# Turning the probabilities of a causal attention layer with VectorE and 16 SBUF transfers instead of TensorE

## The edit

The 20 transposes on TensorE, their bank and their five evictions are gone. VectorE turns the blocks of 32x32 within a unit's probabilities in two instructions of 128x1280, one for each head, and 16 transfers from SBUF to SBUF (32 partitions x 2,560 bytes each, 80 KB) carry each block to its partitions: 14 are issued by SyncE, two by ScalarE behind its exponentials (in the last unit eight each). The value product goes over blocks of 128 columns, 20 in all, and one step later in the pipeline. The scores are released in two groups: the tiles 3 and 1, then 2 and 0; there are three reciprocals for a unit instead of two. The head copy moves from VectorE to ScalarE. The output products of the 8 units of a sequence add up in the freed PSUM bank, so that x is added to once for a sequence. GpSimd's order has the rotation behind the four normalisations. Of removed lines only the first of a longer block is shown.

```diff
@@ -1137,18 +1137,18 @@
         MAX_ORDER = [(3, 0), (3, 1), (1, 0), (1, 1), (2, 0), (0, 0), (2, 1), (0, 1)]
         BANK_MAXED = {(3, 0): 1, (3, 1): 2, (1, 0): 4, (1, 1): 4, (2, 0): 6, (0, 0): 6, (2, 1): 8, (0, 1): 8}
         EXP_ORDER = [(3, 0), (1, 0), (3, 1), (1, 1), (2, 0), (0, 0), (2, 1), (0, 1)]
-        TILES_RAW = {3: 1, 1: 2, 2: 2, 0: 2}
-        FILLS = [[(0, 0, t) for t in range(4)], [(1, 0, t) for t in range(4)],
-                 [(0, 1, 1), (0, 1, 2), (0, 1, 3), (0, 3, 3)], [(1, 1, 1), (1, 1, 2), (1, 1, 3), (1, 3, 3)],
-                 [(0, 2, 2), (0, 2, 3), (1, 2, 2), (1, 2, 3)]]
-        CHUNK_AT = {c: 128 * (4 * f + i) for f, fill in enumerate(FILLS) for i, c in enumerate(fill)}
+        TILES_RAW = {3: 1, 1: 1, 2: 2, 0: 2}
+        CHUNKS = 20
+        MOVES = [(i, j) for i in range(4) for j in range(4)]
+        ACT_MOVES = 2
         q_rope = [tmp_sb(f"q_rope{i}", [128, T]) for i in range(2)]
         k_rope = [tmp_sb(f"k_rope{i}", [128, T]) for i in range(2)]
         rope_part = [tmp_sb(f"rope_part{i}", [128, T]) for i in range(4)]
-        v_tok = [tmp_sb(f"v_tok{i}", [128, TB, 128]) for i in range(3)]
+        v_tok = [tmp_sb(f"v_tok{i}", [128, TB, 128]) for i in range(4)]
         soft = [tmp_sb(f"soft{i}", [128, 2, 1280]) for i in range(2)]
-        softT = tmp_sb("softT", [128, len(FILLS) * 512])
+        turned = [tmp_sb(f"turned{i}", [128, 4, CHUNKS, 32]) for i in range(2)]
+        softT = [tmp_sb(f"softT{i}", [128, 4, CHUNKS, 32]) for i in range(2)]
         neg_max = tmp_sb("neg_max", [128, 2, 8])
         exp_sum = tmp_sb("exp_sum", [128, 2, 8])
         exp_inv = tmp_sb("exp_inv", [128, 2, 8])
@@ -1184,61 +1180,52 @@
                                      start=True, stop=True)
             last.then_inc(sem("proj_raw"), 1)
-        def att_scores(pe, u):
...
+        def score_product(pe, u, hd, t):
+            row = 64 * hd
+            return pe.matmul(score_at(t, hd), q_rope[u % 2][row:row + 64, 128 * t:128 * t + 128],
+                             k_rope[u % 2][row:row + 64, 0:keys(t)], start=True, stop=True)
+        def att_scores_first(pe, u):
             pe.wait_ge(sem("roped"), 4 * u + 4)
             if u == 0:
                 pe.wait_ge(sem("ln_normed"), 20)
             else:
+                pe.wait_ge(sem("s_exp"), 8 * u - 4)
+            score_product(pe, u, 1, 1).then_inc(sem("s_shared"), 1)
+            score_product(pe, u, 0, 3)
+            score_product(pe, u, 1, 3)
+            pe.wait_ge(sem("s_shared"), u + 1)
+            score_product(pe, u, 0, 1).then_inc(sem("s_raw"), 1)
+        def att_scores_second(pe, u):
+            if u:
                 pe.wait_ge(sem("s_exp"), 8 * u)
-            product(0, 2, 0, 256)
...
+            score_product(pe, u, 0, 2)
+            score_product(pe, u, 1, 2)
+            score_product(pe, u, 0, 0)
+            score_product(pe, u, 1, 0).then_inc(sem("s_raw"), 1)
+        def att_values(pe, u):
+            pe.wait_ge(sem(f"chunks_moved{u % 2}"), 16 * len(MOVES) * (u // 2 + 1))
+            pe.wait_ge(sem("proj_read"), 3 * u + 3)
+            if u:
+                pe.wait_ge(sem("pv_read"), u)
+            for t in range(TB):
+                for jc in range(t + 1):
+                    for hd in range(2):
+                        lo, c = 64 * hd, 10 * hd + TILE_AT[t] // 128 + jc
+                        last = pe.matmul(bank[7][lo:lo + 64, 128 * t:128 * t + 128], v_tok[u % 4][:, jc, lo:lo + 64],
+                                         softT[u % 2][:, :, c, :], start=(jc == 0), stop=(jc == t))
+            last.then_inc(sem("pv_raw"), 1)
         def att_output(pe, u):
+            b, p = divmod(u, PAIRS)
             pe.wait_ge(sem("pv_read"), u + 1)
-            pe.matmul(bank[7][:, :], att_wo[:, u % PAIRS, :], head_out[u % 2][:, :], start=True, stop=True) \
+            if p == 0 and b:
+                pe.wait_ge(sem("pair_added"), 2 * b)
+            pe.matmul(bank[6][:, :], att_wo[:, p, :], head_out[u % 2][:, :], start=(p == 0), stop=(p == PAIRS - 1)) \
               .then_inc(sem("att_out"), 1)
         def norm4_pe(pe):
@@ -1260,42 +1247,45 @@
             ln_variance(pe, 4, 3)
         def att_pe(pe):
-            for u in range(-2, UNITS + 1):
...
+            for s in range(-2, UNITS + 2):
+                if 0 <= s + 1 < UNITS:
+                    att_scores_second(pe, s + 1)
+                if s + 2 < UNITS:
+                    att_project(pe, s + 2, 2)
+                if 0 <= s - 2:
+                    att_output(pe, s - 2)
+                if s + 3 < UNITS:
+                    att_project(pe, s + 3, 0)
+                    att_project(pe, s + 3, 1)
+                if s + 2 < UNITS:
+                    att_scores_first(pe, s + 2)
+                if s == UNITS - 1:
                     pe.wait_ge(sem("s_exp"), 8 * UNITS)
                     ln_variance(pe, 5, 0)
-                if u == UNITS:
+                if s == UNITS:
+                    ln_variance(pe, 5, 1)
                     ln_centred(pe, 5, 2)
-                if work:
...
+                    ln_variance(pe, 5, 2)
+                if 0 <= s - 1 < UNITS:
+                    att_values(pe, s - 1)
+                if s == UNITS - 2:
                     pe.wait_ge(sem("proj_read"), 3 * UNITS)
                     ln_centred(pe, 5, 0)
-                if u == UNITS - 1:
-                    ln_variance(pe, 5, 1)
-            ln_variance(pe, 5, 2)
+                if s == UNITS - 1:
+                    ln_centred(pe, 5, 1)
+        def move(queue, u, i, j):
+            queue.dma_start(softT[u % 2][32 * j:32 * j + 32, i, :, :], turned[u % 2][32 * i:32 * i + 32, j, :, :]) \
+              .then_inc(sem(f"chunks_moved{u % 2}"), 16)
+        def att_sp(sp):
+            for u in range(UNITS):
+                sp.wait_ge(sem("p_turned"), 2 * u + 2)
+                if u >= 2:
+                    sp.wait_ge(sem("pv_raw"), B + u - 1)
+                for i, j in MOVES[ACT_MOVES:] if u + 1 < UNITS else MOVES[0::2]:
+                    move(nc.sync, u, i, j)
         def att_exp(act, u, t, hd):
             par, n = u % 2, stat_at(t, hd)
@@ -1312,69 +1302,78 @@
         def att_act(act):
-            def transposed(u, f):
...
             def values(u):
                 act.wait_ge(sem("proj_raw"), 3 * u + 3)
-                if u >= 3:
-                    act.wait_ge(sem("pv_raw"), B + u - 2)
-                nc.scalar.activation(v_tok[u % 3][:, :, :], bank[0][:, :].rearrange("p (i c) -> p i c", i=TB),
+                if u >= 4:
+                    act.wait_ge(sem("pv_raw"), B + u - 3)
+                nc.scalar.activation(v_tok[u % 4][:, :, :], bank[0][:, :].rearrange("p (i c) -> p i c", i=TB),
                                      ACT.Copy).then_inc(sem("proj_read"), 1)
             def norm(u, hd, t):
-                act.wait_ge(sem("s_inv"), 2 * u + (1 if t in (1, 3) else 2))
+                act.wait_ge(sem("s_inv"), 3 * u + (1 if t == 3 else 2 + hd))
                 n = stat_at(t, hd)
                 p = soft[u % 2][:, hd, TILE_AT[t]:TILE_AT[t] + keys(t)]
-                return nc.scalar.activation(p, p, ACT.Copy, scale=exp_inv[:, u % 2, n:n + 1])
-
-            for u in range(-2, UNITS + 1):
-                score, work = 0 <= u + 1 < UNITS, 0 <= u < UNITS
+                nc.scalar.activation(p, p, ACT.Copy, scale=exp_inv[:, u % 2, n:n + 1]).then_inc(sem("p_normed_act"), 1)
+            def heads(u):
+                act.wait_ge(sem("pv_raw"), B + u + 1)
+                if u >= 2:
+                    act.wait_ge(sem("att_out"), u - 1)
+                nc.scalar.activation(head_out[u % 2][:, :], bank[7][:, :], ACT.Copy).then_inc(sem("pv_read"), 1)
+            for s in range(-2, UNITS + 2):
+                score = 0 <= s + 1 < UNITS
+                if 0 <= s < UNITS:
+                    norm(s, 1, 3)
+                    norm(s, 1, 2)
+                if 0 <= s - 2:
+                    heads(s - 2)
                 if score:
-                    att_exp(act, u + 1, 3, 0)
-                if work:
-                    transposed(u, 0)
-                if u + 2 < UNITS:
-                    values(u + 2)
+                    att_exp(act, s + 1, 3, 0)
+                if s + 2 < UNITS:
+                    values(s + 2)
                 if score:
-                    att_exp(act, u + 1, 1, 0)
...
+                    att_exp(act, s + 1, 1, 0)
+                    att_exp(act, s + 1, 3, 1)
+                    att_exp(act, s + 1, 1, 1)
+                    norm(s + 1, 0, 3)
+                    att_exp(act, s + 1, 2, 0)
+                    att_exp(act, s + 1, 0, 0)
+                    norm(s + 1, 0, 2)
+                    att_exp(act, s + 1, 2, 1)
+                    att_exp(act, s + 1, 0, 1)
+                if 0 <= s < UNITS - 1:
+                    act.wait_ge(sem("p_turned"), 2 * s + 2)
+                    if s >= 2:
+                        act.wait_ge(sem("pv_raw"), B + s - 1)
```

(155 more changed lines are left out.)

46 lines of the change are left out of this document (removed).

## The program it belongs to

```python
    def _L2_attn_ref(x, Wq, Wk, Wv, Wo, bo):
        import jax, jax.numpy as jnp
        import numpy as np
        HEADS = 16
        DIM_HEAD = 64
        B, T, C = (4, 256, 128)

        def apply_rope(x):
            d = x.shape[-1]
            seq_len = x.shape[1]
            inv_freq = 1.0 / 10000.0 ** (jnp.arange(0, d, 2, dtype=jnp.float32) / d)
            pos = jnp.arange(seq_len, dtype=jnp.float32)
            ang = pos[:, None] * inv_freq[None, :]
            sin = jnp.sin(ang)[None]
            cos = jnp.cos(ang)[None]
            x1, x2 = (x[..., 0::2], x[..., 1::2])
            rot = jnp.stack([x1 * cos - x2 * sin, x1 * sin + x2 * cos], axis=-1)
            return rot.reshape(x.shape)
        b, t, c = x.shape
        h, d = (HEADS, DIM_HEAD)
        scale = d ** (-0.5)

        def split_heads(z):
            return z.reshape(b, t, h, d).transpose(0, 2, 1, 3).reshape(b * h, t, d)
        q = split_heads(x @ Wq)
        k = split_heads(x @ Wk)
        v = split_heads(x @ Wv)
        q = apply_rope(q)
        k = apply_rope(k)
        sim = jnp.einsum('bid,bjd->bij', q, k) * scale
        causal = jnp.tril(jnp.ones((t, t), dtype=bool))
        sim = jnp.where(causal[None], sim, -jnp.inf)
        attn = jax.nn.softmax(sim, axis=-1)
        out = jnp.einsum('bij,bjd->bid', attn, v)
        out = out.reshape(b, h, t, d).transpose(0, 2, 1, 3).reshape(b, t, h * d)
        return out @ Wo + bo
...
    h = _layernorm(x, axis=-1) * (1 + ca) + sa
    x = x + ga * _L2_attn_ref(h, L2_attn_Wq, L2_attn_Wk, L2_attn_Wv, L2_attn_Wo, L2_attn_bo)
```

## Where the time went without the edit

| what | us |
|---|---|
| median of 3 runs (lowest, highest) | 1315.16 (1312.31, 1319.93) |
| profiled execution, its own time | 1317.96 |
| its span | 1316.1 |
| busy in the span: PE, ACT, DVE, POOL | 1138.3, 887.8, 852.5, 659.1 |
| head copy of a unit, start, and that of the next unit | 601.17, 612.32 |
| first value product of the layer's attention, last | 305.4, 655.5 |

### Profiler output for the unedited kernel

How to read it: one execution, slowest core, us unless ns; L and a number is a source line. 1 busy time by engine, 2 the same in 40 slices (tenths; PEclk the granted TensorE clock), 3 DMA queues, 4 the chain that set the end, 5 groups by cost and what they waited for, 6 DMA issues and landing times.

```text
span 1316.1 us, 30612 instructions
## 1 busy us (share of the span) xinstructions
PE 1138.3 (86%) x11572; PEld 696.8 (53%) x11572; DVE 852.5 (65%) x2306; ACT 887.8 (67%) x2386; POOL 659.1 (50%) x678
## 2 busy tenths in 40 slices
PE   7884069579999999999879999996899888899988
PEld 5431069535555555555424666663566643566643
DVE  3558833367777777777463888884667735676744
ACT  3773013147887887878768788874898863888963
POOL 1012057447777777776240222223988811988820
PEclk8997559789999999999999899998999999999989
DMA  9002118410000000000030222210111100111100
GB/s 330 25 0 64 61 58 279 142 41 1 1 1 1 1 2 1 1 1 1 1 142 1 62 63 63 72 43 33 24 30 30 31 8 0 23 30 29 24 15 33
DMA packets 30336, 58.29 MB, mean 44 GB/s; under 512 B 5443, under 2 KB 17227, under 8 KB 29550
## 3 DMA queue, kind: packets, MB, share of 16 engines
q1 hardware_dynamic: 28142, 54.58, 13.3%
q0 software_dynamic: 2048, 1.74, 0.6%
HBM read 43.26 MB, written 6.55 MB: 38 GB/s over the span
## 4 chain that ended last, share of the span: by engine, by line
PE 62%; ACT 16%; DVE 11%; issue 6%; POOL 3%; DMA 2%; SPq 0%; ACTq 0%; DVEq 0%; POOLq 0%
ACT win_soft_local L1686 7%; PE bank L1234 5%; PE bank L1221 4%; PE pair L1180 4%; PE bank L1654 4%; PE bank L1635 4%; PE bank L1191 4%; PE bank L1674 3%; PE pair L1645 3%; PE bank L2454 2%; PE bank L1666 2%; PE pair L1183 2%; ACT win_sq_local L2235 2%; PE bank L2153 2%; PE pair L1191 2%
## 5 line engine op out<-in xcount | busy, mean ns | idle before, releaser
L1462 POOL TENSOR_TENSOR rope_part<-rope_part,rope_tab 128x512 f32<-128x512 f32 x64 | 81.7, 1276 | 91.1 <-DVE rope_part L1376 91.1
L2373 POOL TENSOR_TENSOR win_part<-win_part,scaled_tab 128x512 f32<-128x512 f32 x64 | 92.0, 1438 | 47.8 <-DVE win_part L2311 47.7
L1686 ACT ACTIVATE win_soft_local<-bank,win_neg_max_local,rq 128x128 f32<-128x128 f32 x256 | 114.2, 474 | 0.0
L1720 POOL TENSOR_TENSOR win_soft_alibi<-win_soft_alibi,win_inv_alibi 128x320 f32<-128x320 f32 x64 | 46.0, 721 | 135.2 <-DVE win_inv_alibi L1709 135.2
L1221 PEld LDWEIGHTS bank<-ident,soft 128*128 128x128 f32 x640 | 69.7, 141 | 80.0 <-ACT softT L1319 44.1
L1303 ACT ACTIVATE soft<-bank,neg_max 128x256 f32<-128x256 f32 (+3 forms) x224 | 111.0, 511 | 0.9 <-DVE neg_max L1382 0.9
L1221 PE MATMUL bank<-ident,soft 128*128 128x128 f32 x640 | 102.1, 282 | 7.5 <-ACT softT L1319 3.7
L278 POOL TENSOR_SCALAR h<-ln_norm,mod 128x512 f32<-128x512 f32 x28 | 24.3, 870 | 153.7 <-DVE ln_norm L262 153.7
L1474 POOL TENSOR_SCALAR soft<-soft,exp_inv 128x128 f32<-128x128 f32 (+1 forms) x128 | 95.8, 767 | 10.9 <-DVE exp_inv L1406 10.9
L1382 DVE CUSTOM_DVE_ANT_0 bank<-bank,att_mask 128x128 f32<-128x128 f32 (+3 forms) x224 | 98.3, 498 | 0.0
L1319 ACT ACTIVATE softT<-bank 128x512 f32<-128x512 f32 x128 | 77.7, 607 | 8.9 <-PE bank L1221 6.7
(11 more groups left out here) (408 smaller groups left out, 3249.7 us busy)
## 6 DMA issues: line engine op xcount, KB each, us to landing
moe_w<-in_moe_w SPq DMA_DIRECT2D x8, 960.0 KB, 6.1
y_tok<-in_moe_w SPq DMA_DIRECT2D x8, 960.0 KB, 6.6
sloped<-in_alibi_bias SPq DMA_DIRECT2D x22, 320.0 KB, 3.0
v_even<-v_odd SPq DMA_DIRECT2D x32, 128.0 KB, 2.2
moe_w<-in_alibi_bias SPq DMA_DIRECT2D x10, 320.0 KB, 2.9
v_even<-v_odd SPq DMA_DIRECT2D x32, 96.0 KB, 2.2
y_dram<-zeros SPq DMA_DIRECT2D x8, 256.0 KB
htok_dram<-htok SPq DMA_DIRECT2D x2, 1024.0 KB
```

The source lines that it names most:

```text
L1462: nc.gpsimd.tensor_tensor(rope_part[2 * piece + 1][:, :], rope_part[2 * piece + 1][:, :], rope_tab[:, 2 * piece + 1, :], ALU.mult).then_in ...
L1686: nc.scalar.activation(a["soft"][u % 2][:, j, :], tile, ACT.Exp, bias=low, scale=rq[:, u % 2, j:j + 1], accum_out=a["sum"][:, u % 2, j:j + ...
L1720: nc.gpsimd.tensor_tensor(a["soft"][u % 2][:, js, :], a["soft"][u % 2][:, js, :], a["inv"][:, u % 2, js].unsqueeze(2).to_broadcast([128, 4 ...
L2373: nc.gpsimd.tensor_tensor(swapped, swapped, scaled_tab[:, 2 * j + 1, :], ALU.mult) \
```

## On the chip

The kernel now needs 0.54% less time.

The changed kernel takes 1311.63 us (median of 13 runs, 1305.05 to 1316.83), the kernel before 1318.89 us in the same comparison; the ratio is 0.9946, 95% interval 0.9929 to 0.9963. The profiled execution took 1311.81 us with a span of 1310.0. That is 7.3 us faster, half of the 14 us forecast.

What follows compares the result with a forecast made beforehand. VectorE was to lead, not alone: rings through its turns at 10 to 10.6 us put a unit at 10.55. From 1315 us, 19 saved over 32 units and 5 given back by the added step made 1301, range 1279 to 1338.

Steps and rivals of the forecast that it cites:

- the forecast had 19: Steady units: 0.6 us saved in each of 32 units, 19 us over the layer.
- the forecast had 5: End of the layer: one more pipeline step (turn, 16 transfers, values, output) gives back about 5 us.
- TensorE falls to about 8 us: TensorE's work in a unit: taking out 20 transposes, 3.2 us, leaves about 8 us of 11.04.
- A turn takes 1.5 to 1.83 us: VectorE's turn of 128x1280, scaled from the 0.73 us shuffle of 512 elements: 1.83 us, or some 1.5 if 0.2 is fixed.
- VectorE goes to between 9.5 and 10.2: VectorE's work in a unit: rises from 8.40 to between 9.5 and 10.2 us, with two turns added.
- VectorE then leads: In each unit VectorE, not TensorE, sets the pace, though not alone: rings with a turn were counted at 10 to 10.6 us.
- rings through the turn: Chains of waits through VectorE's turn that return to their start one unit later, counted at 10 to 10.6 us.
- The one PSUM bank for three projections: Strings ScalarE's value copy, a projection and the rope behind the first turn; part of rings counted at 10 to 10.6 us.
- the 10.55 us forecast for a unit: Time of a unit after the change, taken from rings counted at 10 to 10.6 us; before it was 11.15.
- The strongest way to slower, transfers at a quarter of the rate: Transfers of 32 rows: 0.74 us each, 11.8 us a unit, 1341 us; one in four, shared with a turn well above 1.8.
- the 0.46 of the forecast: SyncE's issues: 14 at some 0.46 us each fit into a unit.
- The rival: Transfers at a quarter of 444 GB/s make the kernel 1341 us; one in four, shared with a turn well above 1.8 us.

## Looking back

### Why the prediction was right in direction and wrong in size

The forecast was 1301 us from 1315, 14 us faster. Measured were 7.3 us, a ratio of 0.9946 (0.9929 to 0.9963), 1311.6 us against 1318.9.

**The main cause.** TensorE's queue set the pace before, with 11.04 us of work in a unit of 11.15, and it still sets it after. The 20 transposes went out of it, its work fell to 8.92 us, and a new wait of 1.53 us came in: 10.45 us a unit, which would save 24 us over the layer, where the forecast had 19. About 10 of these go back at the start and end of the layer (+12.3 and -2.6 us), where the forecast had 5, mainly because the values come a step later. Another 8, for which the forecast had no term, go in disturbed units, most of them at the ends of the sequences, where TensorE waits longer and then runs at half clock.

**TensorE falls to about 8 us.** It fell to 8.92. The forecast took the whole 3.2 us of the transposes' row off TensorE's 11.04, but its rows overlap: those of the matrix products in a unit of the kernel before add up to some 15 us. How much of the missing 1 us that explains is not shown.

**A turn takes 1.5 to 1.83 us, and VectorE goes to between 9.5 and 10.2.** The turn takes 1.51; VectorE goes to 9.23 in a unit away from the ends of the sequences, just below that; 0.09 us of it is the eighth addition to x, as all of them are bunched at a sequence's end.

**VectorE then leads, with rings through the turn.** This step failed. With the second turn cut from 1280 to 128 columns VectorE's work fell to 8.03 us, and a unit away from the ends stayed at 10.44 to 10.56. With six of the ten pairs of value products left out, TensorE alone had less to do (8.15 us instead of 8.92) and the unit fell to 10.01; so rings through the turn that do not pass TensorE's products are no longer than that. The one PSUM bank for three projections had been named in the forecast, but as a link of a chain behind the first turn. It binds on TensorE: the second rope projection stands right behind the first in the queue and waits 1.53 us until VectorE has multiplied and shuffled the first out of the bank, and everything behind it in the queue, scores, values and output, waits too. That the 10.55 us forecast for a unit came close to 10.45 was luck: TensorE's 8.92 and 1.53 us give it, by another path.

**The additional step costs 5 us.** This term was too small: at the start the layer pays nearly a whole unit of 10.45. The first head copy of a unit came 48.0 us behind the layer's first projection instead of 35.7. With the transfers left out and the step kept it came 49.3 us behind, and with the values a step earlier as well 36.2. Some 3 of the 12.3 us go with TensorE's clock: with its wait filled the granted clock there was 0.99 instead of 0.86 and the same stretch took 44.9 us. Some 2.6 us came back behind the last unit.

**What had no term at all.** VectorE's two operations on x, once for a sequence, stand ahead of the rope that TensorE waits for. TensorE's wait grew from 1.53 to 2.63 us there, its granted clock fell from 2.4 to 1.2 GHz for some microseconds, and that unit and the next took 11.82 us each in the first sequence, and 12.35 and 12.89 in the second. With the two operations behind the ropes, nothing else changed, the kernel took 1303.1 us, 8.5 less, and none of the three ends was followed by half clock. With 1.28 us of useless products in the wait of every unit, the clock stayed at 1.00 from 330 to 600 us and the kernel took 1299.8 us, 12 less than the change as it stands. The Trainium skill (TensorE: Matmul & The Clock Gate, What's actually happening) says that "the default state is throttled, and activity releases the throttle"; these two runs agree with it. Not every long wait is followed by half clock: with the values a step earlier and no transfers the wait was 2.62 us at all three ends, and half clock followed one of them. An ordinary wait can be: with the two operations behind the ropes one stretch, at about 537 us, stood behind a wait of 1.74 us. The kernel before had no stretch at half clock between its first and last value product (a granted clock of 1.00 from 305.4 to 655.5 us), with TensorE busy for 11.04 of 11.15 us.

**The strongest way to slower, transfers at a quarter of the rate.** It did not come about. SyncE issued one of 80 KB every 0.59 us, more than the 0.46 of the forecast and still 8.3 us for 14; the median landing was 2.1 us, close to the fastest (2.0), so no queue built up, as it would have with 0.74 us for each in turn. In a run without any transfer, the values a step earlier, a unit took 10.46 us. The rival took 32 rows for a quarter of the paths. The Trainium skill (SBUF — State Buffer, Door 1: The DMA port swizzle) says that 32 consecutive partitions reach 8 of the 16 ports; half of the 444 GB/s seen elsewhere in the trace would move 80 KB in 0.37 us (an estimate), and the landings agree with that rather than with 0.74 us.

What stays open: which waits are followed by half clock, what binds a unit at 10.01 us once TensorE has less to do, and why about half of what the earlier values won at the start of the layer (11.8 us) was given back at its end (5.5).

### What to carry to other kernels

Before a new leader is named, follow the old one's queue in order: work that leaves an engine can leave a wait behind, and an in-order queue with one wait in each round still sets the pace while its busy share is 85%. A step added to a pipeline cost nearly a whole period at the start here, whatever it hides in the middle. Operations that are bunched (once for a sequence instead of once a unit) belong where the engine that follows is not waiting, because a longer idle gap of TensorE can cost its clock as well: here half clock followed at all three ends of the changed kernel.

### What the runs showed of the hardware

- More work on TensorE made the kernel 12 us faster: two products of no use in a wait of 1.53 us kept the granted clock at 1.00 from 330 to 600 us, where it had been 0.97.
- The same TENSOR_SCALAR on x took 1.51 us where it began 0.04 us behind a GpSimd operation of 1.27 us, and 0.47 us in the run that moved it behind the ropes, where GpSimd's operation had only 0.14 us left. In the kernel before it took 0.93 us and ended, too, 0.28 us behind GpSimd's operation. The Trainium skill (SBUF — State Buffer, Who interferes with whom) says that such an operation of VectorE can need a pair of ports that it shares with GpSimd, and that the one that is issued later then waits; the rows agree, as the 1.51 us end 0.28 us behind GpSimd's operation:

```profile
393.16 1.27 POOL L1467 TENSOR_TENSOR rope_part<-rope_part,rope_tab 128x512 f32<-128x512 f32 x1
```

- Transfers from SBUF to SBUF served as a second buffer: with them left out and the values read from the turn's own buffers, the unit grew from 10.45 to 11.65 us.
